# Cross attention: VectorE's step begins with normalising a tile and with the statistics of the one after it

## What was changed

VectorE's step now begins with `norm_x` of tile s+4 and `stats_x` of tile s+5, ahead of `add_y` of tile s-1; before, `stats_x` of tile s+4 stood behind `add_y`, and `norm_x` of the same tile behind `x_sums`. GpSimd's step begins with `rstd_x` of tile s+5, ahead of `rstd_out` of tile s-1. The statistics and 1/deviation of tile 4 are taken ahead of the first step. The loop's last step takes statistics of a tile 32 that doesn't exist, so `xr` gets one more tile, which GpSimd clears at the start; VectorE and ScalarE wait for that clear as well.

```diff
-        xr = sb("xr", [P, TILES, DM])
+        xr = sb("xr", [P, TILES + 1, DM])
...
+            pool.memset(xr[:, TILES, :], 0.0).then_inc(S("p_const"), 1)
...
-            pool.wait_ge(S("p_const"), 6)
+            pool.wait_ge(S("p_const"), 7)
...
             def x_step(i, k):
                 s = 4 * i + k
+                if x_within(i, k, 5):
+                    rstd_x(s + 5, k + 5)
                 if x_after_first(i, k):
                     rstd_out(s - 1)
-                if x_within(i, k, 4):
-                    rstd_x(s + 4, k + 4)
                 if x_within(i, k, 3):
                     head_by_head(s + 3, k + 3)
...
+            rstd_x(4, 4)
             run_x_steps(pool, x_step)
...
-            act.wait_ge(S("p_const"), 6)
+            act.wait_ge(S("p_const"), 7)
...
             def x_step(i, k):
                 s = 4 * i + k
+                if x_within(i, k, 4):
+                    norm_x(s + 4, k + 4)
+                if x_within(i, k, 5):
+                    stats_x(s + 5, k + 5)
                 if x_after_first(i, k):
                     add_y(s - 1)
-                if x_within(i, k, 4):
-                    stats_x(s + 4, k + 4)
                 if x_within(i, k, 3):
                     evac_qv(s + 3, k + 3)
                 if x_within(i, k, 1):
                     x_sums(s + 1, k + 1)
-                if x_within(i, k, 4):
-                    norm_x(s + 4, k + 4)
                 if x_within(i, k, 2):
                     x_max(s + 2)
...
+            dve.wait_ge(S("p_const"), 7)
...
+            stats_x(4, 4)
             x_sums(0, 0)
             run_x_steps(dve, x_step)
```

## The program it belongs to

```python
def _layernorm(x, axis=-1, eps=1e-05):
    m = jnp.mean(x, axis=axis, keepdims=True)
    v = jnp.var(x, axis=axis, keepdims=True)
    return (x - m) / jnp.sqrt(v + eps)
...
xn = _layernorm(x)                       # statistics and normalising: stats_x, rstd_x, norm_x
y = attn(xn, ctx, ctx, mask)             # 16 heads of 8, windows of 32 tokens, W_q, W_k, W_v, W_o
x = x + tanh(g_xattn) * y                # add_y
h = ffn(_layernorm(x))                   # rstd_out, norm_out, then the 6 layers
out = x + tanh(g_ffn) * h
```

## The kernel as it stood

| | |
|---|---|
| time, median of 3 runs | 3615.62 us (3615.39 to 3615.98) |
| the profiled execution | 3615.1 us, its span 3613.2 us |
| busy in the span | PE 92%, DVE 85%, POOL 76%, PEld 76%, ACT 55% |
| mean granted TensorE clock | 0.971 |
| first to last write of x by `add_y` (L1063) | 71.0 to 355.9 us, 32 tiles |
| busy in 60 to 340 us, DVE's costliest | L1028 37.8, L1015 36.7, L1022 35.2, L992 31.3 us |

### One profiled run, no edit

One profiled execution on the slowest core, in us unless ns is written; L12 is line 12 of the kernel. 1 busy time (PEld: TensorE's weight loads), 2 busy tenths in 40 slices (PEclk: granted clock), 3 DMA queues, 4 the chain that ended last, 5 costly groups with the idle time before them and its releaser, 6 DMA issues.

```text
span 3613.2 us, 120006 instructions
## 1 busy us (share of the span) xinstructions
PE 3330.2 (92%) x45756; PEld 2744.2 (76%) x45756; DVE 3073.7 (85%) x4962; ACT 1975.1 (55%) x3753; POOL 2762.8 (76%) x1952
## 2 busy tenths in 40 slices
PE   4776899999999999999999999999999998999997
PEld 3565688887788887788887788887788887788886
DVE  4887799996899996899996899996899996899996
ACT  1333565664556654565664556654565654556653
POOL 2333888885888885888884888884888884888883
PEclk8877899999999999999999999999999999999999
DMA  1000000000000000000000000000000001000001
GB/s 41 8 7 28 12 12 10 7 10 28 12 11 10 8 9 28 13 10 11 7 9 28 15 8 10 7 10 29 15 8 10 7 10 35 9 7 10 9 8 51
DMA packets 149009, 52.26 MB, mean 14 GB/s; under 512 B 124860, under 2 KB 147264, under 8 KB 148032
## 3 DMA queue, kind: packets, MB, share of 16 engines
q1 hardware_dynamic: 148928, 51.03, 5.6%
HBM read 23.85 MB, written 2.10 MB: 7 GB/s over the span
## 4 chain that ended last, share of the span: by engine, by line
PE 57%; ACT 15%; DVE 13%; issue 9%; POOL 4%; DVEq 1%; POOLq 0%; SPq 0%; ACTq 0%; DMA 0%
PE banks L649 36%; PE banks L785 10%; PE banks L774 7%; DVE t L1121 6%; ACT prob L560 6%; ACT sq L556 5%; ACT sq L552 2%; PE banks L703 1%; DVE x_l L1028 1%; PE banks L747 1%; POOL frs L466 1%; DVE x_p L1227 1%; DVE x_nm L1015 1%; ACT x_qm L614 1%; PE banks L899 1%
## 5 line engine op out<-in xcount | busy, mean ns | idle before, releaser
L432 POOL TENSOR_TENSOR rinv<-rinv,neghalf 128x16 f32<-128x16 f32 x384 | 1124.0, 2927 | 32.0
L442 POOL TENSOR_TENSOR qk<-t,rinv 128x1024 f32<-128x1024 f32 x384 | 732.0, 1906 | 30.1
L552 ACT ACTIVATE sq<-banks 128x512 f32<-128x512 f32 x385 | 231.3, 601 | 945.0 <-PE banks L649 944.6
L424 POOL TENSOR_TENSOR sq<-sq 128x512 f32<-128x512 f32 x384 | 493.8, 1286 | 286.1 <-ACT sq L556 286.1
L649 PE MATMUL banks<-wqkv_hi,xs_hi 128*128 128x512 f32 (+1 forms) x1538 | 594.6, 387 | 19.1 <-POOL wqkv_lo L409 4.2
L649 PE MATMUL banks<-wqkv_hi,xs_lo 128*128 128x512 f32 (+1 forms) x1538 | 524.6, 341 | 0.0
L649 PE MATMUL banks<-wqkv_lo,xs_hi 128*128 128x512 f32 (+1 forms) x1538 | 523.8, 341 | 0.0
L1106 DVE TENSOR_TENSOR t<-banks,tab 128x1024 f32<-128x1024 f32 x385 | 467.9, 1215 | 20.1 <-ACT sq L556 20.1
L1112 DVE TENSOR_TENSOR banks<-banks,tab 128x1024 f32<-128x1024 f32 x384 | 473.3, 1233 | 12.6
L1121 DVE TENSOR_TENSOR t<-banks,t 128x1024 f32<-128x1024 f32 x384 | 467.9, 1219 | 1.0
L785 PE MATMUL banks<-ident,qk 128*128 128x128 f32 x3072 | 441.9, 282 | 23.2 <-POOL qk L442 23.2
(11 more groups left out here) (122 smaller groups left out, 6264.2 us busy)
## 6 DMA issues: line engine op xcount, KB each, us to landing
wcur<-in_L_ffn_Wqkv_dram SPq DMA_DIRECT2D x7, 1536.0 KB, 6.4
xc<-xf SPq DMA_DIRECT2D x193, 32.0 KB
xc<-xf SPq DMA_DIRECT2D x386, 15.8 KB
wide<-xf SPq DMA_DIRECT2D x48, 128.0 KB
wide<-xf SPq DMA_DIRECT2D x96, 63.0 KB
wcur<-in_L_ffn_Wo_dram SPq DMA_DIRECT2D x7, 512.0 KB, 7.7
xr<-in_x_dram SPq DMA_DIRECT2D x4, 512.0 KB, 6.4
ctxs<-in_ctx_dram SPq DMA_DIRECT2D x32, 64.0 KB, 1.7
```

What stands on the lines that cost most here:

```text
L424: pool.tensor_tensor(sq[:, k, :, :, 0:DH // 2], sq[:, k, :, :, 0:DH // 2], sq[:, k, :, :, DH // 2:DH], ALU.add).then_inc(S("a_fold"), 1)
L432: pool.tensor_tensor(rinv[:, k, :, :], rinv[:, k, :, :], neghalf[:, :].rearrange("p (a b) -> p a b", a=2), ALU.pow).then_inc(S("a_rinv"), 1)
L442: pool.tensor_tensor(qk[:, k, :, :, :], t1[:, k, :, :, :], rinv[:, k, :, :].unsqueeze(3).to_broadcast([P, 2, HH, DH]), ALU.mult).then_inc( ...
L552: act.activation(sq[:, k, 0, :, :], src[:, 0, :].rearrange("p (h d) -> p h d", d=DH), ACT.Square).then_inc(S("a_sq_q"), 1)
```

## A guess before measuring

The prediction took the chain of waits between VectorE and TensorE in the cross attention as the bound. 28 x (1.6 - 0.15) = 41 us gained, up to 1 us lost at the start: 3574 us, range 3562 to 3586.

## On the chip

The edit saved 1.4% of the run time.

The changed kernel took 3563.44 us (median of 4 runs, 3561.38 to 3565.47), the kernel before 3615.55: ratio 0.9857, 95% interval 0.9843 to 0.9871. It is faster by 52 us. The profiled execution's span went from 3613.2 to 3559.6 us, the mean granted TensorE clock from 0.971 to 0.977.

A forecast was written before the change was run, and what follows sets the result against it.

The forecast's parts named there:

- 28 steps of 1.45 us: Cross attention: each of 28 steps loses 1.6 us less 0.15 us overflow, 41 us in sum.
- The stall beside GpSimd: Cross attention, norm_x: some 0.75 us of its 1.07 us is a stall beside GpSimd's spreading of the queries.
- What the move frees between `add_y` and the scaling of the output: VectorE's run in each step: norm_x taken out frees about 1.0 us, stats_x 0.6, together 1.6 us.
- What the two cost where they went: Head of the step: norm_x and statistics, 0.95 us, fit VectorE's average wait of 0.97; estimated overflow 0.15 us a step.
- A limit of TensorE at a step of 8.3 us: Cross attention: TensorE's 7.95 us of work stands against a step of about 8.3, so part could be lost.
- The clock as a small gain: TensorE in the cross attention: denser work might raise its clock and give a little more; no size given.
- The way to slower: Head of the step: norm_x still meets GpSimd's spreading, holds add_y back 0.75 us; 28 x 0.3 us, 3624 us; slower 0.02.
- The start and the layers: Start of the cross attention costs up to 1 us; the six layers behind keep their time.

## Looking back

### Why the prediction was right, and which of its terms was too small

The forecast was 3574 us, 42 less than before; measured were 3563.44, 52 less, inside the range of 3562 to 3586 but near its lower end. The forecast's terms (28 steps of 1.45 us, and up to 1 us for the start) give 3575 to 3576 us; the 1 or 2 us below that have no term of their own.

**Main cause.** The kernel got 52 us faster because the steps of the cross attention, which is a ring of waits between VectorE and TensorE with one step per tile, each lost 1.85 us (9.55 to 7.70 us; 51.2 us over the whole stage). Two parts carry it. `norm_x`, VectorE's normalising of a tile, took 1.12 us on average while GpSimd spread the queries over the heads, and 0.34 us at the head of the step: 21.7 us. And VectorE's wait for TensorE ahead of `add_y`, which adds the attention's output to x, fell from 28.0 to 4.6 us over 29 steps, because `norm_x` and the statistics of a tile now run in it, and in a smaller part because TensorE ran at more of its clock: 23.4 us.

- **The stall beside GpSimd: right.** The forecast read 0.75 us of `norm_x` as a stall, because it ended just behind GpSimd's instruction; measured were 0.78. With `norm_x` and the row maxima exchanged in the kernel before, and nothing else, it took 0.34 us and the kernel 0.9937 of its time. With only `norm_x` put back behind the row sums in the changed kernel, its 1/deviation ready long before, it took 0.65 to 0.80 us. From 60 us on, that kernel and the one before have 56 of these instructions: 54 ended 0.07 to 0.09 us behind GpSimd's, whether they had started 0.74 or 1.33 us into it, and the other two started behind its end (66.80 us against 66.63 in the kernel before) and took 0.33 us. The Trainium skill's page "SBUF — State Buffer", section "Who interferes with whom", says that VectorE and GpSimd share a pair of SBUF ports, that whoever comes first holds it for the whole instruction, and that `tensor_scalar` can need it while `tensor_reduce` on this chip never does. The traces agree: the `tensor_scalar` waits for GpSimd's end, and the row sums and row maxima take 1.22 us beside the spreading too. That it is the ports, and not something else the two engines share, no run here shows.
- **What the move frees between `add_y` and the scaling of the output: right.** Forecast 1.6 us a step, measured 1.72 (6.88 to 5.16 us).
- **What the two cost where they went: this term was mis-sized.** The forecast put 0.95 us of durations into a wait of 0.97 us and took an overflow of 0.15 us a step off the gain. But the stretch from the scaling to the next `add_y` got shorter by 0.12 us (2.65 to 2.53 us). First, the two are cheaper than their durations say, as `norm_x` and the statistics each start before the instruction ahead has ended: the shortest such stretch grew from 1.80 to 2.38 us, so they cost 0.58 us. Second, TensorE was granted more of its clock, 0.80 before and 0.89 after. An estimate of the two from the kernel before: with every such stretch below 2.38 us raised to 2.38, its mean would be 2.76 us, an overflow of 0.11 rather than 0.15; the 0.23 us from there to the measured 2.53, some 6 us of the whole gain, go with the higher clock. 0.27 us in 28 steps are 7.6 of the 10.6 us by which the forecast fell short; the 0.12 us of the point above are 3.4 more.
- **A limit of TensorE at a step of 8.3 us: it did not come.** The forecast set TensorE's 7.95 us of busy time against a step of 8.3 us, and was ready to lose a part. Those 7.95 us were measured at a clock of 0.67, in one of the long steps (9.9 us). In a step after the change it was busy for 5.37 us, at 0.92. Busy time at a low clock is no bound on a step that will leave the engine less idle.
- **The clock as a small gain: right, and it is not the cause.** With TensorE's products of probabilities and values done twice, the kernel before rose from a clock of 0.80 to 0.87 and took 0.9983 of its time, some 6 us less. The same in the changed kernel raised the clock from 0.87 to 0.95 and changed the time by 0.3 us (3558.74 to 3558.40). The extra products themselves cost about 3 us in the last two steps of either kernel, so the clock is worth a little more than these differences, yet far less than 52 us. The Trainium skill's page "TensorE: Matmul & The Clock Gate", section "What's actually happening", has two states, half and full clock; the eight transposes in 1.92 or 1.04 us agree.
- **The two halves of the change are not additive.** With only `norm_x` at the head the kernel took 0.9878 of the time before, with only the statistics there 0.9904, with both 0.9861 on another chip (0.9857 in the first runs). The parts sum to 2.18%, the whole is 1.39%, which fits that either one already uses up part of the same wait.
- **The way to slower: it did not come.** It was that `norm_x` would meet the spreading at the head of the step as well. The spreading ended at 190.33 us and `norm_x` started at 192.44: it didn't.
- **The start and the layers.** The forecast gave up to 1 us for the start and nothing for the six layers. The first write of `add_y` came 0.3 us earlier rather than later, and what follows the cross attention took 3252.6 us for 3255.0 (spans less 307.0 and 358.2), 2.4 us less in one execution of each.

### What to carry to other kernels

An instruction of VectorE that ends just behind a long one of GpSimd, and takes a third of the time elsewhere, is likely stalled rather than slow: exchanging it with a neighbour that GpSimd doesn't stall is worth a run before anything else is moved. Work for a later tile, moved to where its engine waits anyway, should be priced by the distances from start to start, not by durations. And where an engine waits because another runs at a low clock, the bound has to be worked out again for the clock of the denser step.

### What the runs showed of the hardware that I had not expected

The granted clock settled into a pattern of four steps: in the changed kernel the eight transposes took 1.92 us, at half clock, in one step (8.21 us), 1.04 us, at full clock, in the next and the third after it, and 1.07 to 1.39 us in the one between (these three 7.53 us), through most of the stage. Adding 16 small products to each step, 0.9 us of work (2.04 us for 1.11), made the kernel before slightly faster, 0.9983 (0.9973 to 0.9993): they fell into TensorE's idle time ahead of the transposes, and the mean clock rose from 0.80 to 0.87.

VectorE's `tensor_scalar` beside GpSimd's long instruction did not slow down by a fixed factor: it ended 0.07 to 0.09 us behind that instruction's end. Started 1.33 us into it, it took 0.65 us; started 0.21 us into it, in the first steps of the kernel before, 1.76 us (44.13 us against 43.92), where it takes 0.34 us by itself.
